# Routed experts on gathered tokens in an eight-core retention and mixture-of-experts layer

## The diff under test

The host hands over the expert weights in one row of 24 KB of bf16 to be (48 KB of f32) for each partition of each expert. At the start the kernel casts all 16 experts to a bf16 copy in HBM, `wst`. Attention also stores its normed rows to HBM (`xl2d`). After attention and a barrier, the gating of all 16 tiles runs in one batch between the steps of the shared expert; it computes for each token and choice a slot, and for each slot the tokens in it. Each expert has one fixed tile of 256 rows, and tokens beyond that go to 15 tiles whose expert is found at run time. A tile gathers its rows by indirect DMA, transposes them, runs one expert, and stores its output rows to HBM (`yo`). An indirect weight load whose index is past the last expert transfers nothing. At the end each token's two rows are gathered, weighted and added to the shared part. The scheduler also drops waits that another wait implies.

```diff
     for n in ("wq", "wk", "wv", "wg", "wo"):
         dma("pool", wbf[n][:, :], w_in[n][:, :], (), (f"{n}bf",), f"cast_{n}")
         for ch in range(8):
             dma("sp", wT[n][:, ch, :], wbf[n][0:D, ch * 128:(ch + 1) * 128],
                 (f"{n}bf",), (f"{n}T",), f"tr_{n}{ch}", transpose=True)
...
+    for e in range(E):
+        dma("pool", wst[e * 128:(e + 1) * 128, :].rearrange("p (a b) -> p a b", b=2048),
+            wexp[e * 128:(e + 1) * 128, :].rearrange("p (a b) -> p a b", b=2048), (), (f"wst{e}",), f"cast_e{e}")
...
-            (xr,), (xr, f"xscr_{t}"), f"spill{t}")
+            (xr,), (f"xscr_{t}",), f"spill{t}")
+        dma("sp", xl2d[t * 128:(t + 1) * 128, :], ks_bf[:, :], ("ks_bf",), (f"xl2d{t}",), f"xl2w{t}")
...
+    sch.barrier()
+    dma("pool", wsh[:, :, :, :].rearrange("p w c n -> p (w c) n"),
+        wsh_in.rearrange("p w (c n) -> p (w c) n", n=D), (), ("wsh",), "ld_wsh")
...
+    def load_w(s):
+        b = s % 3
+        if s < E:
+            dma("sp", ring[:, b, :], wst[s * 128:(s + 1) * 128, :], (f"wst{s}",), (f"ring{b}",), f"w{s}")
         else:
...
+            def g(eng, b=b, i=i):
+                return eng.indirect_dma_start(
+                    out=ring[:, b, :], out_offset=None, in_=wst[:, :],
+                    in_offset=bass.IndirectOffsetOnAxis(ap=widx[:, i:i + 1], axis=0),
+                    bounds_check=E * 128 - 1, oob_is_err=False)
+            sch.add("pool", g, reads=["widx"] + [f"wst{e}" for e in range(E)], writes=(f"ring{b}",),
+                    dma=True, tag=f"w{s}")
...
+    def gather_x(s):
+        for c in range(2):
+            j = (2 * s + c) % 3
...
+                    out=xg[:, j, :], out_offset=None, in_=xl2d[:, :],
+                    in_offset=bass.IndirectOffsetOnAxis(ap=idt[:, col:col + 1], axis=0))
...
+    def routed_h(s):
+        b = s % 3
+        w1 = ring[:, b, 0:4096].rearrange("p (c i) -> p c i", i=INTER)
+        w3 = ring[:, b, 4096:8192].rearrange("p (c i) -> p c i", i=INTER)
+        for ich in range(4):
...
+                for tp, w in ((0, w1), (1, w3)):
+                    for ch in range(8):
+                        i = eng.matmul(pb[:, tp * 256:(tp + 1) * 256], w[:, ch, ich * 128:(ich + 1) * 128],
+                                       xgT[:, ch, :], start=(ch == 0), stop=(ch == 7))
...
+    load_w(0)
+    load_w(1)
+    gate_steps = gating()
+    shared_steps = itertools.chain(shared_h(0, hS[:, 0, :, :], "hS0"), shared_h(1, hS[:, 1, :, :], "hS1"))
+    next(gate_steps)
+    for _ in shared_steps:
+        next(gate_steps, None)
+    for _ in gate_steps:
+        pass
+    gather_x(0)
+    tr_x(0)
+    load_w(2)
+    for s in range(NSLOT):
+        if s + 1 < NSLOT:
+            gather_x(s + 1)
+        routed_h(s)
+        if s + 1 < NSLOT:
+            tr_x(s + 1)
+        routed_y(s)
+        if s + 3 < NSLOT:
+            load_w(s + 3)
+    for t in range(3):
+        fetch_y(t)
+    for t in range(NT):
+        if t == 8 or t == 12:
+            g = t // 4
+            for _ in shared_h(g, hT2[:, g - 2, :, :], f"hS{g}"):
+                pass
+        hs = hS[:, t // 4, :, :] if t < 8 else hT2[:, t // 4 - 2, :, :]
+        final_tile(t, hs, f"hS{t // 4}")
+        if t + 3 < NT:
+            fetch_y(t + 3)
```

More of the change, by code:

```diff
@@ L27 @@
 ROPE_BASE = 10000.0
-STAGE = os.environ.get("KSTAGE", "full")
-KRET = os.environ.get("KRET", "d")
-KOWNT = int(os.environ.get("KOWNT", str(NT)))
+CAP = 256
+NDYN = 15
+NSLOT = E + NDYN
+NCOL = NSLOT * 2
+WROW = 24 * INTER
+BIG = 1e30
 SBUF_BASE = 16512
@@ L38 @@
     ENG = ("pe", "dve", "act", "pool", "sp")
+    QUEUES = ("sp", "pool", "act")
     NLANES = 8
@@ L57, in add @@
             if w is not None:
[L58 to L63, removed]
+                war.add(w)
+            war.update(self.readers.get(r, ()))
+        deps = set()
+        for d in raw | war:
+            if d == idx:
+                continue
+            dop = self.ops[d]
+            same = dop["eng"] == engine and not dop["dma"] and not dma
+            if same and (engine in ("pe", "sp") or (engine != "dve" and d not in raw)):
+                continue
+            deps.add(d)
+        op = dict(idx=idx, eng=engine, fn=fn, deps=deps, dma=dma, tag=tag,
+                  need_inc=False, inc_after=None, sem=engine, lane_wait=None,
+                  waits=[], lanes=None)
         if dma:
@@ L78, in add, with barrier @@
             self.last_writer[r] = idx
-            self.readers[r] = [idx]
+            self.readers[r] = []
         return idx
-    def barrier(self):
+    def barrier(self, engines=ENG):
         last = {}
         for op in self.ops:
-            last[op["eng"]] = op["idx"]
-        lane_vc = {}
+            if not op["dma"] and not op["tag"].startswith("bar_"):
+                last[op["eng"]] = op["idx"]
+        lanes = {}
         for qe, nq in self.lane_use.items():
@@ L90, in barrier @@
                 if uses:
[L91 to L95, removed]
+                    lanes[f"{qe}.q{q}"] = 16 * uses
+        for e in engines:
+            i = self.add(e, lambda eng: None, tag=f"bar_{e}")
+            self.ops[i]["deps"] = {v for v in last.values()}
+            self.ops[i]["lanes"] = dict(lanes)
     def finalize(self):
@@ L109, in finalize @@
         self.final_counts = dict(cnt)
+        known = {e: {} for e in self.ENG}
+        clock = {}
         for op in self.ops:
-            vc = {}
-            for d in sorted(op["deps"]):
-                if d == op["idx"]:
-                    continue
[L115 to L126, removed]
+            k = known[op["eng"]]
+            wanted = {}
+            for d in sorted(op["deps"], reverse=True):
+                dop = self.ops[d]
+                sem, v = dop["sem"], dop["inc_after"]
+                if k.get(sem, 0) >= v:
+                    continue
+                wanted[sem] = max(wanted.get(sem, 0), v)
+                for s2, v2 in clock[d].items():
+                    if k.get(s2, 0) < v2:
+                        k[s2] = v2
+            for sem, v in (op["lanes"] or {}).items():
+                if k.get(sem, 0) < v:
+                    wanted[sem] = max(wanted.get(sem, 0), v)
+                    k[sem] = v
+            if op["lane_wait"] is not None:
+                sem, v = op["lane_wait"]
+                if k.get(sem, 0) < v:
+                    wanted[sem] = max(wanted.get(sem, 0), v)
+                    k[sem] = v
+            op["waits"] = sorted(wanted.items())
+            if op["inc_after"] is not None:
+                c = dict(k)
+                c[op["sem"]] = op["inc_after"]
+                clock[op["idx"]] = c
     def run_engine(self, engine_name, eng, sems):
-        seen = defaultdict(int)
         for op in self.ops:
@@ L132, in run_engine @@
                 continue
[L133 to L148, removed]
+            for sname, v in op["waits"]:
+                eng.wait_ge(sems[sname], v)
             inst = op["fn"](eng)
@@ L168, in alloc, with _layout @@
         return t
+def _layout():
+    at, out = 0, {}
+    for name, n in (("k4", 4), ("k16", E), ("thr", 7), ("e256", E), ("ce", E), ("i15", NDYN), ("one", E),
+                    ("rst", E * NT), ("tcol", NT), ("gb", E), ("pcol", 1)):
+        out[name] = (at, at + n)
+        at += n
+    out["n"] = at
+    return out
+KST = _layout()
 def build_nc():
@@ L180, in build_nc @@
     gate_w = din("gate_w", [E, D])
[L181 to L187, removed]
+    wexp = din("wexp", [E * 128, WROW])
+    brow = din("brow", [E * 128, 8])
+    wsh_in = din("wsh", [128, 3, 8 * D])
+    bsh_in = din("bsh", [128, 16])
+    be2_in = din("be2", [E + 1, D])
+    kst_in = din("kst", [128, KST["n"]])
+    kbf_in = din("kbf", [128, 3, 128], BF16)
     ident_in = din("ident_in", [128, 128], BF16)
@@ L208, in build_nc @@
     ident = A.alloc("ident", [128, 128], BF16)
-    ident_f = A.alloc("ident_f", [128, 128], F32)
+    epscol = A.alloc("epscol", [128, 1], F32)
+    mhalf = A.alloc("mhalf", [128, 1], F32)
+    kst = A.alloc("kst", [128, KST["n"]], F32)
+    kbf = A.alloc("kbf", [128, 3, 128], BF16)
+    tri_bf, ones_bf, i128_sb = kbf[:, 0, :], kbf[:, 1, :], kbf[:, 2, :]
+    k4_sb, k16_sb, thr_sb, e256_sb, ce_sb, i15_sb, one_sb, rst_sb, tcol_sb, gb_bc, pcol = (
+        kst[:, KST[n][0]:KST[n][1]] for n in
+        ("k4", "k16", "thr", "e256", "ce", "i15", "one", "rst", "tcol", "gb", "pcol"))
+    combine_fm = A.alloc("combine_fm", [E + 1, TCORE], BF16)
+    biasT = A.alloc("biasT", [128, E, 8], F32)
+    bsT = A.alloc("bsT", [128, 16], F32)
+    be2_sb = A.alloc("be2_sb", [E + 1, D], BF16)
+    wsel = A.alloc("wsel", [128, 2, NT], F32)
+    slot_i = A.alloc("slot_i", [128, 2, NT], I32)
+    widx = A.alloc("widx", [128, NDYN], I32)
+    idt = A.alloc("idt", [128, NCOL], I32)
+    bdyn = A.alloc("bdyn", [128, 2, 8], F32)
+    fst = A.alloc("fst", [128, 3, 12], F32)
+    fmv = A.alloc("fmv", [128, 3, 4], F32)
+    gateT = A.alloc("gateT", [128, 8, E], BF16)
```

(164 more changed lines are left out.)

664 lines of the change are left out of this document (277 added, 387 removed).

## What the kernel has to compute

```python
# attention: LN, q/k/v/g projections, rope, decayed retention (no softmax), gate, wo, LN, residual
def gate(xf):                                  # 16 experts in 4 groups
    scores = softmax(xf @ gate_w.T)
    # keep the 2 best groups (by the sum of their two best), then the 2 best experts
    return weights, idx
def ffn(x):                                    # x: tokens x 1024, already layer-normed
    weights, idx = gate(xf)
    combine = (one_hot(idx, 16) * weights[..., None]).sum(1)
    h1 = einsum('td,edi->tei', xf, We1) + be1  # We1, We3: 16 x 1024 x 512
    h3 = einsum('td,edi->tei', xf, We3) + be3
    h = silu(h1) * h3
    yo = einsum('tei,eid->ted', h, We2) + be2  # We2: 16 x 512 x 1024
    y = einsum('te,ted->td', combine, yo)
    z = silu(xf @ ws1 + bs1) * (xf @ ws3 + bs3) @ ws2 + bs2   # 1024 x 1024 each
    return y + z
x = x + layernorm(attn(layernorm(x)))
x = x + layernorm(ffn(layernorm(x)))
```

## The kernel as it stood

| | |
|---|---|
| time, median of 3 | 4495.1 us (4487.96 to 4531.9) |
| span of the profiled execution, slowest core | 4519.4 us |
| TensorE busy | 2797.8 us (62%), 13,084 matmuls |
| VectorE busy | 1634.7 us (36%) |
| ScalarE busy | 447.4 us (10%) |
| DMA, mean over the span | 44 GB/s |

### Its profile

One profiled execution on the slowest core, in us unless ns is written; L12 is line 12 of the kernel. 1 busy time (PEld: TensorE's weight loads), 2 busy tenths in 40 slices (PEclk: granted clock), 3 DMA queues, 4 the chain that ended last, 5 costly groups with the idle time before them and its releaser, 6 DMA issues.

```text
span 4519.4 us, 37250 instructions; the slowest of 8 cores (4455.2 to 4519.4 us)
## 1 busy us (share of the span) xinstructions
PE 2797.8 (62%) x13084; PEld 1258.3 (28%) x13084; DVE 1634.7 (36%) x3649; ACT 447.4 (10%) x662; POOL 94.8 (2%) x120
## 2 busy tenths in 40 slices
PE   0035555555544444443543515999999889999997
PEld 0012222222222221221221212434444334444342
DVE  0035656565643333333333343222222432222214
ACT  0000000000010111111101101110110110110101
POOL 0000000000000000000000000000000000000000
PEclk9986777677766666766666657999999899999787
DMA  9410010010000000000000005262452642453521
GB/s 120 79 43 28 24 33 24 24 33 28 24 10 10 10 10 19 10 10 19 10 10 19 5 5 89 47 106 44 74 86 42 135 90 48 68 93 47 84 38 70
DMA packets 155193, 199.53 MB, mean 44 GB/s; under 512 B 46690, under 2 KB 120434, under 8 KB 154690
## 3 DMA queue, kind: packets, MB, share of 16 engines
q0 software_dynamic: 94384, 123.81, 17.5%
q1 hardware_dynamic: 60626, 73.36, 5.7%
HBM read 293.65 MB, written 27.30 MB: 71 GB/s over the span
## 4 chain that ended last, share of the span: by engine, by line
PE 54%; DVE 25%; issue 8%; DMA 7%; ACT 3%; SPq 2%; DVEq 1%; another core or an unknown queue 0%; ACTq 0%; POOLq 0%
PE pA L377 8%; PE pB L377 7%; PE pS L924 6%; PE pA L924 3%; PE pB L924 3%; PE pKT L924 3%; PE pT L924 3%; PE pQT L924 3%; PE pO L924 3%; PE pO L974 3%; PE pT L974 3%; PE pQT L974 3%; PE pKT L974 3%; DVE R_all L431 2%; SPq L296 2%
## 5 line engine op out<-in xcount | busy, mean ns | idle before, releaser
L377 PE MATMUL pA<-wkT,xlnfm 128*128 128x512 bf16 x512 | 276.0, 539 | 262.7 <-DVE xlnfm L367 194.0
L377 PE MATMUL pA<-wqT,xlnfm 128*128 128x512 bf16 x128 | 69.5, 543 | 377.2 <-DVE xlnfm L367 377.2
L924 PE MATMUL pA<-Xln_fm,wr 128*128 128x512 bf16 x576 | 238.1, 413 | 96.7 <-DVE cb_bf L908 84.1
L948 DVE TENSOR_TENSOR hcm<-h1s,cb_bf 128x1024 bf16<-128x1024 bf16 x128 | 88.6, 693 | 562.2 <-PE pS L924 334.9
L377 PE MATMUL pB<-wkT,xlnfm 128*128 128x512 bf16 x512 | 273.0, 533 | 0.0
L924 PE MATMUL pS<-Xln_fm,wr 128*128 128x512 bf16 x1152 | 269.3, 388 | 0.1
L974 PE MATMUL pO<-wr,h 128*128 128x512 bf16 x576 | 226.5, 393 | 19.6 <-DVE xres L1020 19.5
L924 PE MATMUL pB<-Xln_fm,wr 128*128 128x512 bf16 x576 | 237.4, 412 | 0.0
L974 PE MATMUL pQT<-wr,h 128*128 128x512 bf16 x576 | 227.3, 395 | 12.7 <-DVE xres L1020 12.7
L974 PE MATMUL pKT<-wr,h 128*128 128x512 bf16 x576 | 227.2, 394 | 0.0
L974 PE MATMUL pT<-wr,h 128*128 128x512 bf16 x576 | 226.5, 393 | 0.0
(11 more groups left out here) (209 smaller groups left out, 4052.9 us busy)
## 6 DMA issues: line engine op xcount, KB each, us to landing
wr<-We POOLq DMA_DIRECT2D x96, 1024.0 KB, 11.6
xtile<-x_pre SPq DMA_DIRECT2D x48, 512.0 KB, 3.8
wr<-ws POOLq DMA_DIRECT2D x12, 1024.0 KB, 12.1
xtile<-x_own SPq DMA_DIRECT2D x16, 512.0 KB, 3.8
xscr<-xtile SPq DMA_DIRECT2D x16, 512.0 KB, 2.6
xres<-xscr SPq DMA_DIRECT2D x16, 512.0 KB, 3.2
out<-xres SPq DMA_DIRECT2D x16, 512.0 KB, 2.6
wq_bf<-wq POOLq DMA_DIRECT2D x1, 2048.0 KB, 23.8
```

What stands on the lines that cost most here:

```text
L377: return eng.matmul(pb[:, :], xf_ap[:, ch * 128:(ch + 1) * 128], wT[wname][:, ch, half * 512:(half + 1) * 512], start=(ch == 0), stop=(ch ...
L924: return eng.matmul(pb[:, :], wsrc[:, s1, ch, ich * 128:(ich + 1) * 128], Xln2_fm[:, ch, tok0 + th * 512:tok0 + (th + 1) * 512], start=(ch ...
L948: return eng.tensor_tensor(hcm[:, :], h1s[:, :], cb_bf[:, :], ALU.mult)
```

## Forecast, written ahead of the run

TensorE set the pace behind attention; after the change, transfers bound real routed slots and expert copies delay the start. 4495 - 1879 + 800 + 400 = about 3,815 us; predicted 3,800 us, range 3,480 to 4,080.

## Timing with the edit

Faster: a run takes 10.5% less time than it did.

The changed kernel took 4025.7 us (4024.22 to 4036.38, 4 runs) against 4493.1 us in the same comparison: ratio 0.8951, 95% interval 0.8906 to 0.8996. It is 467 us faster; the forecast was 3,800 us with a range of 3,480 to 4,080.

What follows compares the result with a forecast made beforehand.

Steps and rivals of the forecast that it cites:

- the two large terms: Behind attention, 1,879 us become about 800; before attention, copies at the start add about 400 us.
- The expert part: From 2755 us on: 7,040 matmuls become 2,400 (600 us at 250 ns), so about 800 us against 1,879.
- Gating with the first half of the shared expert: After the barrier: shared weights 60 us, shared part under which gating hides 60, first gather 15.
- Expert tiles: Routed slots: 480 us; a real slot bound by transfers at about 16 us, some seven empty ones about 13.
- Output stage: At the end of the kernel, with 288 matmuls of the shared part: 180 us.
- The strongest way to a slower kernel: Software loads of 3.1 MB take 36 us for each of 31 slots, copies starve the start by 500: 4,550 us; slower 0.02.
- The copies at the start: 50 MB of expert copies take 320 to 480 us and starve weight transposes and x loads, delaying attention about 400 us.
- Attention itself: The attention stage, between the start and gating, stays as it was.

## Afterwards

### Why the prediction was right, and where it missed

The forecast was a time far below the old one, 3,800 us with 3,480 to 4,080 as the range; measured were 4,026. It had the two large terms with the right sign and near their size. Of the 226 us between, 185 lie in the expert part. The start took 42 us more than forecast and attention, forecast as unchanged, 42 less; that these cancel is luck. The other 40 are arithmetic: terms from a profiled execution of 4,519 us were taken from a median of 4,495, and 3,815 was rounded down.

**The expert part.** The forecast was that 1,879 us of gating and dense experts become 800 us, since 7,040 matmuls become the equivalent of 2,400, 600 us of work. Measured: 985 us, of which TensorE was busy for 603, against 1,631 before. This is the main cause of the gain: 894 us less, on one profile against the other. The work was right; what it missed is waits, on the slowest core as follows.

- *Gating with the first half of the shared expert*, put at 135 us, took 157. TensorE waited 58.7 us of it for the shared weights after the barrier, as forecast (60).
- *Expert tiles*, put at 480 us (16 us each, bound by transfers, and 13 for each of seven empty ones): 545. The 16 fixed tiles took 15.5 us each, with transfer engines 93% busy at 302 GB/s over the first fifteen, so that bound was right. Ten of the 15 run-time tiles had an expert, not eight, and this is where the term was too small: eight of the ten took 24.2 us each. In each of these ScalarE stood 13.5 to 15.8 us, and TensorE behind it 9.4 to 11.7, for a bias that waited behind 3 MB of weights in the same queue. That was the bias of the tile two later, which goes into the buffer that this tile has yet to read: there are two bias buffers, and a bias is issued three tiles ahead. With a bias buffer for each tile, and row gathers issued ahead of weights, such a tile took 19.2 us and the stage fell by 66 us (469 against 535, medians of eight cores). The kernel took 61 us less, 3,926.3 against 3,987.1, both with plain weight loads. How much is due to which of the two edits was not tested. The wait could be read from the code, and was not.
- *Output stage*, put at 180 us: 278, and 283 with the wait for the last expert rows ahead of it. Its fetches claimed the names of the weight buffers as well as their own, so that 48 transfers of about 4 us went strictly one behind the other, 14.4 us per tile. With the claim kept for the first three tiles alone the stage took 186 us instead of 282 (medians) and the kernel 97 us less (3,890.5 against 3,987.1). The forecast summed work and did not follow the names.

The strongest way to a slower kernel was that a run-time tile's 3.1 MB in the software queue take 36 us. They landed 12.2 to 15.1 us after issue, so this did not come about.

**The copies at the start.** The forecast was that sixteen expert copies starve the small-packet loads of the other queue until they end, for about 400 us. The first matmul came 442 us later (722 against 280 us): the mechanism and nearly the size. While the copies ran the transfer engines served the two queues with equal numbers of packets: 1,658 of the copies and 1,615 of the transposes in the same 425 us, 28 KB in one and about 270 bytes in the other. The runs make it more precise in two ways.

It is not special to transposes: with plain loads of 128 rows in their place one load took 44 us beside the copies and 2.7 us after, and the first matmul still came at 675 us. And it is not the 470 us of transfer. With the copies held back until weights, tables and the first x tile had landed, the kernel took 3,785.9 us against 3,987.1: 439 us won at the start and 227 given back (median), since an x tile then took 38 us instead of 20. With those same copies in pieces of 1 KB, the engines just as full, a tile took 21 us and the kernel 3,584.9 us. So 402 of the 439 us that large copies cost the start were a matter of order and packet length, and 50 MB of copying beside attention cost attention 30 us. (That was shown with plain weight loads; small copies beside the transposes were not tried.)

The first try to show this failed for an instructive reason. Behind the weights alone, the copies met a table of 2,048 pieces of 32 bytes, 64 KB in all; the first matmul came at 692 us, with 1,676 packets sent by each queue in 430 us. What stood behind that table in its queue, the tables for x and x itself, inherited its wait.

The Trainium skill (DMA: Bandwidth & Descriptors, section Queues, rings and completion order) says that each engine serves its queues in turn and switches only at the end of a packet. The traces agree: 1,676 against 1,676 packets, and 1,328 against 1,328 with x tiles in the place of the table.

**Attention itself** was taken as unchanged and took 42 us less (2,318 against 2,360; 36 less by the medians of eight cores). In the kernels that share it and run it free of the copies the medians were 2,308 to 2,314 us. The granted clock was not higher (0.67 against 0.69). Whether the dropped waits of the scheduler account for the difference was not tested.

### What to carry to other kernels

In this kernel a background copy was cheap in bytes and dear in long packets. Before putting bulk copies beside loads that something waits for, count the pieces of those loads and multiply by the time of one copy packet over 16 engines. Here that gave 33 us for 128 rows, and 38 to 44 were measured, so take it as a lower estimate. Then either put the copies behind those loads or cut the copies small. When a change shrinks the arithmetic to little more than a third, the next bounds are the waits it brings along, so follow every name that a transfer claims, and compare how many buffers it has with how far ahead it is issued. Here names claimed without need cost 97 us. Two buffers under a load issued three tiles ahead, together with the order of issue, cost 61, and they also let a later tile's values overwrite ones still to be read.

### What the runs showed of the hardware that was not expected

- A copy between two HBM tensors with a cast made packets of 28 KB written when its innermost pieces were 2,048 elements (1,792 packets for 50 MB) and of 0.8 KB with 512 elements walked over rows (64,526 packets): 36 times as many, where 4 times fewer elements had suggested 2 to 4. Its rate fell only from 106 to 94 GB/s (bytes of the software queue from 300 to 650 us, both beside x tiles).
- A transfer of 64 KB in pieces of 32 bytes outlasted 430 us beside large packets.
